# A four-layer DiT stack on one core: GpSimd begins the transfers that load the score stacks

### What does this kernel compute?

```python
    def _attn(q, k, v):
        scale = 1.0 / math.sqrt(HEAD_DIM)
        scores = jnp.einsum('bqhd,bkhd->bhqk', q, k) * scale
        w = jax.nn.softmax(scores, axis=-1)
        out = jnp.einsum('bhqk,bkhd->bqhd', w, v)
        B, Lq = (out.shape[0], out.shape[1])
        return out.reshape(B, Lq, D_MODEL)
...
    xn = _adaln(x, noise_emb, ln1_w, ln1_b)
    qkv = xn @ qkv_w.T
    q, k, v = jnp.split(qkv, 3, axis=-1)
    q = _rope(q.reshape(B, L, N_HEADS, HEAD_DIM))
    k = _rope(k.reshape(B, L, N_HEADS, HEAD_DIM))
    v = v.reshape(B, L, N_HEADS, HEAD_DIM)
    sa = _attn(q, k, v) @ sa_out_w.T
    x = res + sa
...
    h = jax.nn.gelu(xn @ ffn_w1.T + ffn_b1, approximate=False)
    x = res + (h @ ffn_w2.T + ffn_b2)
```

### What does the change do?

The transfers `lh` and `ll` move from SyncE's list to GpSimd's. The code that begins them is the same with `pool` for `sp`, with one more wait for the query stack: it waits itself until the stack's last reader is done, since it no longer stands behind the zeros on one queue. The zeros get a semaphore of their own. The estimated costs from which the fixed orders are made are set anew: 2.4 and 1.2 us of the issuing engine for `lh` and `ll` in place of 1.26 and 0.63, and longer landings. So all engines' lists are made again.

```diff
-ISSUE = {"ldw": 2.5, "zq": 0.63, "lh": 1.26, "ll": 0.63, "sd": 0.63}
+ISSUE = {"ldw": 2.5, "zq": 0.63, "lh": 2.4, "ll": 1.2, "sd": 0.63}
...
     if name == "lh":
-        return 3.2 if context else 4.4
+        return 4.3 if context else 5.5
     if name == "ll":
-        return 2.6 if context else 3.7
+        return 3.2 if context else 4.3
...
-            return [add("lh", j, "sp", [add("ph", j, "act", [high]), none]), add("ll", j, "sp", [add("pw", j, "sp", [low]), none])]
+            return [add("lh", j, "pool", [add("ph", j, "act", [high]), none]), add("ll", j, "pool", [add("pw", j, "sp", [low]), none])]
...
-                busy[eng] = now + (took if eng != "sp" and st.name != "ph" else ISSUE.get(st.name, 0.43))
+                busy[eng] = now + (took if eng != "sp" and st.name not in ("ph", "lh", "ll") else ISSUE.get(st.name, 0.43))
...
-        x_stored = slot_sems("x_stored")
+        x_stored, zeros_placed = slot_sems("x_stored"), slot_sems("zeros_placed")
...
-            return parts_placed[way(low)][low.slot], 16 * (3 if low.j else 4) * low.nth_way
+            return parts_placed[way(low)][low.slot], 16 * 3 * low.nth_way
...
-                    sp.dma_start(rows_of(st)[0:P:4], src).then_inc(parts_placed[0][st.slot], 16)
+                    sp.dma_start(rows_of(st)[0:P:4], src).then_inc(zeros_placed[st.slot], 16)
...
-                    elif st.name == "lh":
-                        place_high(st)
-                    elif st.name == "ll":
-                        place_low(st)
...
                 def score_rows(st):
                     s, blk, u = st.slot, st.blk, st.j
                     queries, keys = queries_of(st), k_self[own(st)] if blk.whole else k_cross[cross_of(st)]
+                    pe.wait_ge(zeros_placed[s], 16 * of(st, "zq").nth)
                     pe.wait_ge(*placed(of(st, "ll", 0)))
                     pe.wait_ge(*placed(of(st, "ll", 1)))
                     buf = fill_scores(st)
...
             @block.gpsimd
             def _(pool):
                 n_gated, read = 0, None
+
+                def place_high(st):
+                    if way(st):
+                        before = of(st, "qkv", 1).prior["own" if way(st) == 1 else "cross"]
+                        if before is not None:
+                            pool.wait_ge(weighed, before.nth_all)
+                    elif of(st, "zq").prior["queries"] is not None:
+                        pool.wait_ge(*score_filled(of(st, "zq").prior["queries"]))
+                    pool.wait_ge(*stored_high(of(st, "ph", st.j)))
+                    src = parts_dram[st.slot, way(st), :, 0, 0:width(st)].rearrange("(i e) k -> e i k", i=PAIRS // FC)
+                    for part in ((1, 2), (1, 3), (1, 3))[way(st)]:
+                        pool.dma_start(rows_of(st)[part:P:4], src).then_inc(parts_placed[way(st)][st.slot], 16)
+
+                def place_low(st):
+                    if way(st):
+                        before = of(st, "qkv", 1).prior["own" if way(st) == 1 else "cross"]
+                        if before is not None:
+                            pool.wait_ge(weighed, before.nth_all)
+                    elif of(st, "zq").prior["queries"] is not None:
+                        pool.wait_ge(*score_filled(of(st, "zq").prior["queries"]))
+                    pool.wait_ge(*stored_low(of(st, "pw", st.j)))
+                    src = parts_dram[st.slot, way(st), :, 1, 0:width(st)].rearrange("(i e) k -> e i k", i=PAIRS // FC)
+                    part = (3, 2, 2)[way(st)]
+                    pool.dma_start(rows_of(st)[part:P:4], src).then_inc(parts_placed[way(st)][st.slot], 16)
+
                 for st in plan.order["pool"]:
                     s, blk = st.slot, st.blk
-                    if st.name == "rs":
+                    if st.name == "lh":
+                        place_high(st)
+                    elif st.name == "ll":
+                        place_low(st)
+                    elif st.name == "rs":
                         pool.wait_ge(var_ready, of(st, "ln").nth_all)
                         pool.tensor_tensor(rstd[s][:, :], var_eps[s][:, :], minus_half[:, :], ALU.pow).then_inc(rstd_ready, 1)
                     elif st.name == "crs":
```

More of the change, by code:

```diff
@@ L850, in width, with rows_of @@
             return FC * CTXP if way(st) == 2 else FC * S
+        def rows_of(st):
+            stack = (lambda: queries_of(st), lambda: k_self[own(st)], lambda: k_cross[cross_of(st)])[way(st)]()
+            return stack[:, :, :].bitcast(F32).rearrange("p (i c) k -> p i (c k)", c=FC)
         def wait_parts(eng, st):
@@ L920, in store_low @@
                     sp.dma_start(parts_dram[st.slot, way(st), :, 1, 0:n], parts_of(st).bitcast(F32)[:, 1, 0:n]).then_inc(low_stored[way(st)][st.slot], 16)
-                def rows_of(st):
-                    stack = (lambda: queries_of(st), lambda: k_self[own(st)], lambda: k_cross[cross_of(st)])[way(st)]()
-                    return stack[:, :, :].bitcast(F32).rearrange("p (i c) k -> p i (c k)", c=FC)
                 def place_zeros(st):
```

### What did one profiled run look like?

How to read it: one execution, slowest core, us unless ns; L and a number is a source line. 1 busy time by engine, 2 the same in 40 slices (tenths; PEclk the granted TensorE clock), 3 DMA queues, 4 the chain that set the end, 5 groups by cost and what they waited for, 6 DMA issues and landing times.

```text
span 3085.0 us, 56897 instructions
## 1 busy us (share of the span) xinstructions
PE 2930.1 (95%) x20989; PEld 2064.4 (67%) x21058; DVE 1848.4 (60%) x4659; ACT 1485.6 (48%) x2325; POOL 290.2 (9%) x340
## 2 busy tenths in 40 slices
PE   6889999999999989998899999999989999999999
PEld 5455666666666766665667777777757677766777
DVE  2567555665455356666455666665657676767652
ACT  0324644543444535544445555555554556464654
POOL 0000000000001121110111112111000000000000
PEclk9989999999899999897889999999989999999999
DMA  4444333333332265662434434343335433343420
GB/s 140 137 138 147 95 99 93 122 96 104 87 96 89 73 196 177 178 193 86 158 104 126 123 122 134 118 144 97 107 104 167 144 111 121 110 127 98 130 76 18
DMA packets 279143, 369.34 MB, mean 120 GB/s; under 512 B 32458, under 2 KB 158218, under 8 KB 278556
## 3 DMA queue, kind: packets, MB, share of 16 engines
q1 hardware_dynamic: 246620, 318.63, 34.5%
q10 hardware_dynamic: 32256, 47.07, 4.3%
HBM read 224.49 MB, written 110.97 MB: 109 GB/s over the span
## 4 chain that ended last, share of the span: by engine, by line
PE 76%; DVE 11%; DMA 5%; issue 3%; ACT 2%; SPq 1%; POOL 0%; ACTq 0%; DVEq 0%; POOLq 0%
PE gen L1196 11%; PE gen L1059 10%; PE gen L1145 9%; PE gen L1187 9%; PE gen L1024 9%; DVE row_max L1484 6%; PE score L1120 5%; PE score L1094 4%; PE score L1081 3%; PE gen L1156 3%; PE gen L1033 2%; PE score L1126 2%; PE score L1115 2%; PE gen L1103 2%; PE score L1076 2%
## 5 line engine op out<-in xcount | busy, mean ns | idle before, releaser
L1306 ACT ACTIVATE probs<-score 128x1024 f32<-128x1024 f32 (+1 forms) x576 | 572.5, 1024 | 416.6 <-PE score L1120 268.9
L1484 DVE TENSOR_REDUCE row_max<-score 128x4 f32<-128x1024 f32 (+1 forms) x640 | 651.7, 1048 | 179.9 <-PE score L1081 96.7
L1196 PE MATMUL gen<-w_w,hT 128*128 128x256 f32 x1536 | 367.5, 394 | 4.5 <-ACT hT L1328 2.5
L1187 PE MATMUL gen<-xnT,w_w 128*128 128x256 f32 x1536 | 367.6, 386 | 2.3 <-ACT hT L1328 1.1
L1338 POOL TENSOR_TENSOR rstd<-var_eps,minus_half 128x2 f32<-128x2 f32 x160 | 113.1, 707 | 2398.2 <-DVE var_eps L1381 2397.1
L1196 PEld LDWEIGHTS gen<-w_w,hT 128*128 128x128 f32 x1536 | 293.9, 196 | 59.8 <-issue 14.7
L1187 PEld LDWEIGHTS gen<-xnT,w_w 128*128 128x128 f32 x1536 | 281.4, 191 | 48.9 <-issue 8.5
L1313 ACT COPY oT<-gen 128x512 f32<-128x512 f32 x224 | 131.3, 589 | 231.5 <-PE gen L1145 227.1
L1328 ACT ACTIVATE hT<-gen,b_b 128x256 f32<-128x256 f32 x384 | 160.3, 473 | 155.9 <-PE gen L1187 154.6
L1251 ACT ACTIVATE xnT<-gen,mod_all 128x256 f32<-128x256 f32 x288 | 147.2, 568 | 157.6 <-PE gen L1033 157.5
L1081 PEld LDWEIGHTS score<-k_self,q_stack 64*128 64x128 f32 x1536 | 116.6, 192 | 141.4 <-issue 138.8
(11 more groups left out here) (137 smaller groups left out, 4293.5 us busy)
## 6 DMA issues: line engine op xcount, KB each, us to landing
q_stack<-parts_scratch SPq DMA_DIRECT2D x336, 256.0 KB, 3.7
parts_scratch<-parts ACTq DMA_DIRECT2D x160, 256.0 KB, 2.6
parts_scratch<-parts SPq DMA_DIRECT2D x160, 256.0 KB, 2.8
k_self<-parts_scratch SPq DMA_DIRECT2D x144, 256.0 KB, 4.1
q_stack<-zeros_scratch SPq DMA_DIRECT2D x112, 256.0 KB, 3.9
q_stack<-maxT SPq DMA_DIRECT2D x224, 128.0 KB, 2.7
k_cross<-parts_scratch SPq DMA_DIRECT2D x192, 78.0 KB, 2.5
x_scratch<-x SPq DMA_DIRECT2D x48, 256.0 KB, 3.2
```

The source lines that it names most:

```text
L1187: mm = pe.matmul(buf[:, i * S:i * S + S], w["w1"][:, fc, col:col + P], xnT[s][:, fc, :], start=fc == 0, stop=fc == FC - 1)
L1196: mm = pe.matmul(buf[:, 0:D], hT[:, j, c * P:c * P + P], w["w2"][:, j, :], start=j == 0, stop=j == FFC - 1)
L1306: act.activation(probs[st.probs][0:keys, :, :], score[st.fill.buf][0:keys, :, :].rearrange("p a (r q) -> p (a r) q", r=2), ACT.Exp, bias=k ...
L1484: dve.tensor_reduce(dst, src, AX_X, ALU.max).then_inc(max_done[b], 1)
```

### What were the times without the change?

| | before |
|---|---|
| median of 3 runs | 3075.63 us (3061.51 to 3076.68) |
| the profiled execution | 3086.77 us |
| its span in the profile | 3085.0 us |
| granted TensorE clock, mean | 0.951 |
| TensorE busy (matmul) | 2930.1 us, 95% |
| VectorE busy | 1848.4 us, 60% |
| ScalarE busy | 1485.6 us, 48% |
| GpSimd busy | 290.2 us, 9% |
| mean DMA rate | 120 GB/s |

### What was predicted before the run?

The prediction took TensorE to bound the kernel, busy 2930.05 of 3085.00 us. From 3075.6 us it took 7 us for SyncE's relief and added 14 us for delayed roots: about 3083 us, between 3050 and 3125.

### Did it help?

The edit cost 0.83% of the run time.

The changed kernel took 3094.93 us (median of 5, 3088.71 to 3101.64), the kernel before, timed beside it, 3071.85 us. The ratio is 1.0083 with an interval of 1.0052 to 1.0113: the change made it slower by 0.83%, 23 us.

A forecast was written before the change was run, and what follows sets the result against it.

The forecast's parts named there:

- the sign: Whole kernel: slower, about 3083 us from 3075.6 us; chance 0.36 for slower by over 0.5%, 0.24 for faster by over 0.5%.
- the likeliest case: Whole kernel: time within 0.5% of the kernel before, chance 0.40.
- roots held up behind loads: GpSimd's list: 160 roots may stand behind loads, 0.9 us each, 144 us over all; one tenth surfacing adds 14 us.
- the new orders: All engines' remade lists: could shift the time by some 10 us either way; not in the sum.
- later loads: TensorE's score matmuls: waited 1.3 us for a load, once, in the kernel before; no cost for later landings was counted.
- The gain on SyncE: SyncE's list reaches stores and maxima sooner: at most 13.5 us of TensorE's waits (12.2 and 1.3) saved, half counted, 7 us.

### Why was the prediction right and where it was wrong?

The change made the kernel slower by 0.83%, 23 us, 3094.93 us against a forecast of 3083 us. The range of 3050 to 3125 us held it and the sign was right, but the likeliest case, no difference above 0.5%, was not what came. That the forecast is within 12 us is partly luck: its largest term, roots held up behind loads, stands for a cost that arose elsewhere.

**The main cause.** The slowdown has two parts of like size. The fixed orders made from the new estimates cost 0.36% (0.13 to 0.58%) with SyncE still beginning every load (3085.06 us). GpSimd beginning the loads costs 0.30% (0.04 to 0.56%) with the old orders kept (3082.9 us). Together they make 1.0066, and the changed kernel measured 1.0077 beside them.

**Orders: the step that failed.** The prediction put the new orders down as a shift of some 10 us either way and left it out of the sum. They cost 11 us, and 0.67% when gelu and exponential were made one function in both. The estimates count 1.2 us of GpSimd for a load that took it 0.56 us. With 1.1 us for two loads and 0.55 us for one, and GpSimd still beginning all, the kernel took 3064.98 us, ratio 0.9993 to before. So with these lists the move shows no cost beyond its interval (0.996 to 1.0026). That isn't because the waits went away: TensorE idled 165.6 us, more than the 154.9 us of before, and the granted clock was higher, 0.966 in the mean of ten runs against 0.958.

Where the new orders lose their time is read from the traces: from 1700 to 1900 us TensorE was busy 198.16 us at clock 1.00 before and 189.30 us at 0.92 in the changed kernel, and waited for VectorE's row maxima, as bunched row scores filled the two score buffers. Up to 1700 us the new orders do better: in the pair without gelu they are 179 matmuls ahead there, at a clock of 0.96 against 0.94. Over the whole run the waits for row maxima rose by 3 us only with the orders alone (37.2 to 40.4 us) and by 2 to 5 us in the changed kernel's two profiles. No run changed those steps alone, so what makes up the rest of the 11 us stays open. The plan's own TensorE idles 14.3 us more, and 15.8 us more ahead of row scores.

**It wasn't ScalarE's tables.** The new orders load ScalarE's tables 16 times more. With gelu replaced by an exponential no table changed, and the new orders were still behind. The 145 table loads of the kernel before cost it 0.33% in all.

**Roots: the right engine, the wrong wait.** The prediction gave GpSimd's queue 14 us for roots held up behind loads. VectorE's wait for roots rose by 8 us only, 27.2 to 35.5 us, and TensorE's wait for normalised rows by 5.4 us, 16.0 to 21.4 us. With the old orders, where the queue's part stands alone, TensorE's wait for normalised rows rose by 1.3 us, and what grew was its wait for key loads, from 11 to 35.9 us. The 9 us that this part cost are less, since other waits shrank. The prediction had put nothing down for later loads, as it read 1.3 us of waiting for them in the kernel before. That reading was short: 10.9 us more stood under "issue" in the list of waits, each ended about 0.09 us after a key load had landed.

**The gain on SyncE: the size met, the reason not shown.** The prediction counted 7 us, half of 12.2 us waited for the maxima's transfers and 1.3 us for a load; the wait for maxima fell to 4.4 us, by 7.8. But it fell to 7.7 us with the new orders and all loads still on SyncE, to 5.7 us with the old orders and GpSimd's queue, and it was 7.8 us in a kernel with the old queue and orders and more table loads. With the lower load estimates and GpSimd's queue it was 11.9 us. So a relieved SyncE isn't shown as the cause, and the gain is too small to show against the rest.

**Open.** Why key loads reach TensorE late from GpSimd's queue. The start isn't it: 1.32 us to the first packet against 1.36 us. Nor, for self-attention keys, is the landing: 4.0 us in the median against 4.1 us; for context keys it was 3.0 against 2.5 us. Holding the loads back until the stores could go left 33.5 of 35.9 us. No run tells how long a key load stands in GpSimd's list behind a root, a bias or a query load that still waits for its store; in the changed kernel GpSimd idled 518.1 us in such waits ahead of the query loads. Two queues share the same DMA engines, as the Trainium skill says on page "DMA: Bandwidth & Descriptors", section "Issuing engines are not separate DMA queues": starting on several engines saves only the time of the issuing one. The trace agrees: the packets of the two queues took 19.5 and 15.0% of the 16 engines' time in the changed kernel, and those of SyncE's one queue 34.5% before. No run isolated what the sharing does to one load. Nor is it known why the two parts add up, though in the changed kernel TensorE waited only 8.2 us for key loads.

### What carries over to other kernels?

Where a plan fixes every engine's order, a change of its estimates is a change of the kernel: cut it off from the change of engine by running each alone, and put the measured duration in (0.56 us here, not 1.2) before judging the move. One remade list is one sample, though: the plan's own length moved by up to 20 us when a load's estimate was moved by 5%. A wait that the list of waits puts under "issue" may still be one for a transfer: set its end beside the landings. An added cost prices only the place where it is added: 0.86 us for a table load ahead of an exponential, 0.07 us for those that the plan placed. And a transfer that nobody waits for is hidden by its present queue and order, not by nature.

### What did the runs show of the hardware?

Runs of one kernel differ with the granted clock: of 25 runs of the kernel before, the fastest took 3052.93 us at 0.964 and the slowest 3086.47 us at 0.955, more than the whole effect of the change. In the trace the clock stands at full speed (2.4 GHz) or at half (1.2 GHz), and a mean between mixes the two: at half for 301 of 3085 us in the kernel before. The clock differs between orders too. The kernel with the lower load estimates waited 43.6 us for key loads and still matched the kernel before, at a mean clock of 0.966 over its runs against 0.958; in its profile the clock stood at half for 190 of 3063 us. In the kernel before, TensorE was busy 99% at clock 1.00 from 1700 to 2100 us; where it was busy 94 to 95%, with gaps, from 1700 to 1900 us in the new orders, the clock was 0.91 to 0.94. The two are seen together; no run shows which brings the other. A sum of waits alone doesn't give the time.
